# Dense tiles of a graph kernel: which engine makes the wide one-hot and which the narrow one

## The edit

ScalarE now makes the wide one-hot `kr` by the square and the relu, in place and without the weight. VectorE makes the narrow one-hot `lw` and multiplies the weight into it. The two biases are kept with the other sign, the buffer `sq` goes, and ScalarE waits for 17 steps of VectorE's setup in place of 11 before its first square, which now waits for the matmul that frees its slot of `kr`.

```diff
-    CONST_STEPS = 11
+    CONST_STEPS = 17
-                sq = sb(st, "sq_d", [P, 4, P])
-  step(dve.scalar_tensor_tensor(nlo[:, :], src_i[:, :], float(P), sci[:, 0:ND], ALU.mult, ALU.subtract))
+  step(dve.scalar_tensor_tensor(low_c[:, :], src_i[:, :], -float(P), sci[:, 0:ND], ALU.mult, ALU.add))
...
-  step(dve.tensor_scalar(key[:, :], key[:, :], far[:, :], None, ALU.add))
+  step(dve.tensor_scalar(nkey[:, :], nkey[:, :], far[:, :], -1.0, ALU.add, ALU.mult))
 # VectorE
-                        def key_rows(t):
-
-                            n = NB * dense_w[dense_of[t]]
+                        def low(t):
                             if t >= 4:
                                 dve.wait_ge(d_mm, t - 3)
-                            dve.tensor_scalar(kr[:, t % 4, 0:n], iotaK[:, 0:n], key[:, t:t + 1], w_c[:, t:t + 1],
-                                              ALU.is_equal, ALU.mult).then_inc(d_kr, 1)
+                            dve.tensor_scalar(lw[:, t % 4, :], iotaK[:, 0:P], low_c[:, t:t + 1], w_c[:, t:t + 1],
+                                              ALU.is_equal, ALU.mult).then_inc(d_lw, 1)
 # ScalarE
                         def square(t):
-                            if t >= 4:
-                                act.wait_ge(d_lw, t - 3)
-                            act.activation(sq[:, t % 4, :], iotaK[:, 0:P], ACT.Square, bias=nlo[:, t:t + 1]).then_inc(d_sq, 1)
-
-                        def low(t):
-
-                            act.wait_ge(d_sq, t + 1)
+                            n = NB * dense_w[dense_of[t]]
                             if t >= 4:
                                 act.wait_ge(d_mm, t - 3)
-                            act.activation(lw[:, t % 4, :], sq[:, t % 4, :], ACT.Relu, bias=1.0, scale=-1.0).then_inc(d_lw, 1)
+                            act.activation(kr[:, t % 4, 0:n], iotaK[:, 0:n], ACT.Square, bias=nkey[:, t:t + 1]).then_inc(d_sq, 1)
+
+                        def key_rows(t):
+                            n = NB * dense_w[dense_of[t]]
+                            act.wait_ge(d_sq, t + 1)
+                            act.activation(kr[:, t % 4, 0:n], kr[:, t % 4, 0:n], ACT.Relu, bias=1.0, scale=-1.0).then_inc(d_kr, 1)
...
                                 if t + 1 < ND:
                                     square(t + 1)
-                                low(t)
+                                key_rows(t)
```

More of the change, by code:

```diff
@@ L218, in build @@
         relP = sb(first_layer, "relP", [P, n_tiles - ND])
-        key = sb(first_layer, "key", [P, ND])
-        nlo = sb(first_layer, "nlo", [P, ND])
+        nkey = sb(first_layer, "nkey", [P, ND])
+        low_c = sb(first_layer, "low_c", [P, ND])
         dense_sum = ExitStack()
@@ L527, in _ @@
                             rel = relS if a1 <= DP else relD
-                            ins = dve.scalar_tensor_tensor(key[:, a0:a1], src_h[:, a0:a1], float(wd), rel[:, a0:a1], ALU.mult, ALU.add)
+                            ins = dve.scalar_tensor_tensor(nkey[:, a0:a1], src_h[:, a0:a1], float(wd), rel[:, a0:a1], ALU.mult, ALU.add)
                         step(ins)
-                        step(dve.tensor_scalar(key[:, :], key[:, :], far[:, :], None, ALU.add))
+                        step(dve.tensor_scalar(nkey[:, :], nkey[:, :], far[:, :], -1.0, ALU.add, ALU.mult))
                         def digits(b):
@@ L616, in _ @@
                             for t in dense_at.get(s, []):
-                                key_rows(t)
+                                low(t)
                             for t in dense_at.get(s - 2, []):
```

## What the kernel has to compute

```python
gathered = edge_val[:, None] * x[edge_col]                     # edge_col = dst, edge_val = weight
agg = jax.ops.segment_sum(gathered, edge_row, num_segments=N_NODES)   # edge_row = src
out = relu(jnp.matmul(agg, kernel) + bias)
x = layernorm(x + out)
# the second layer (messages through an MLP, segment sum, MLP, layernorm) follows
```

## The kernel as it stood

| | value |
|---|---|
| median of 3 runs | 1388.83 us |
| profiled execution, its own time | 1393.28 us |
| its span | 1391.5 us |
| TensorE busy | 1149.9 us (83%) |
| VectorE busy | 790.6 us (57%) |
| ScalarE busy | 635.8 us (46%) |
| GpSimd busy | 805.5 us (58%) |
| L586 VectorE `kr`, 188 times, mean | 469 ns |

### One profiled run, no edit

The page is one execution under the profiler, slowest core; times in us unless marked ns, Lnnn a source line. Parts: engine busy times, 40 slices in busy tenths (PEclk is TensorE's granted clock), DMA queues, the critical chain, the costliest instruction groups (busy, mean ns, idle before and its releaser), DMA issues. The chain is left out here.

```text
span 1391.5 us, 20536 instructions
## 1 busy us (share of the span) xinstructions
PE 1149.9 (83%) x4757; PEld 522.5 (38%) x4757; DVE 790.6 (57%) x2211; ACT 635.8 (46%) x1379; POOL 805.5 (58%) x673
## 2 busy tenths in 40 slices
PE   6257788677898819887999999999988898699996
PEld 5134443333565504332222222222333333255554
DVE  8288899788443235616555555555555565233355
ACT  3235555344332203335666666666666676210001
POOL 1178888767888814337777776777766563113222
PEclk9668889788999959997999999999999999899998
DMA  8767777766888757959999999999999997212110
GB/s 304 267 97 124 113 115 119 136 90 103 125 128 115 94 165 258 349 183 283 299 282 277 263 267 275 281 276 264 273 280 260 247 272 196 79 38 91 53 40 32
DMA packets 150335, 261.31 MB, mean 188 GB/s; under 512 B 22188, under 2 KB 83757, under 8 KB 149436
## 3 DMA queue, kind: packets, MB, share of 16 engines
q0 software_dynamic: 62512, 136.01, 43.9%
q1 hardware_dynamic: 86732, 113.52, 28.3%
q10 hardware_dynamic: 960, 10.35, 1.9%
HBM read 196.69 MB, written 63.11 MB: 187 GB/s over the span
## 5 line engine op out<-in xcount | busy, mean ns | idle before, releaser
L1303 POOL DMA_INDIRECT gat_ma<-A_scratch,sci x392 | 375.7, 958 | 167.0 <-issue 98.0
L1421 PE MATMUL ps_p_ma<-rhs_ma,lhs_ma 128*128 128x512 f32 x784 | 406.8, 629 | 42.4 <-DMA lhs_ma<-in_eaT 22.6
L825 POOL DMA_INDIRECT table_scratch<-msg_q,idx_q x204 | 334.8, 1641 | 112.9 <-issue 53.8
L1386 ACT ACTIVATE gat_ma<-gat_ma 128x512 f32<-128x512 f32 x392 | 240.8, 622 | 160.5 <-DVE gat_ma L1325 157.9
L1325 DVE TENSOR_TENSOR gat_ma<-ps_p_ma,gat_ma 128x512 f32<-128x512 f32 x392 | 259.3, 681 | 1.4 <-PE ps_p_ma L1421 1.1
L1421 PEld LDWEIGHTS ps_p_ma<-rhs_ma,lhs_ma 128*128 128x128 f32 x784 | 124.3, 191 | 280.1 <-DVE gat_ma L1325 138.0
L745 PE MATMUL ps_k_d<-kr_d,lw_d 128*128 128x250 f32 (+3 forms) x376 | 151.7, 524 | 66.5 <-DVE M L601 45.0
L1343 DVE TENSOR_TENSOR sumT<-ps_t_ma,sumT 128x128 f32 x264 | 75.4, 285 | 138.0 <-PE ps_t_ma L1440 135.4
L745 PEld LDWEIGHTS ps_k_d<-kr_d,lw_d 128*128 128x128 f32 x376 | 72.6, 224 | 122.5 <-issue 70.0
L1432 PE MATMUL ps_a_ma<-gat_ma,hot_ma 128*32 128x512 f32 x784 | 105.2, 608 | 6.0 <-ACT gat_ma L1386 6.0
L1372 ACT ACTIVATE sq_ma<-drow_ma,nwin 64x512 f32<-64x512 int32 (+1 forms) x132 | 79.7, 604 | 34.6 <-DMA drow_ma<-in_dst_row 34.4
(11 more groups left out here) (152 smaller groups left out, 1381.5 us busy)
## 6 DMA issues: line engine op xcount, KB each, us to landing
rhs_ma<-B_scratch SPq DMA_DIRECT2D x132, 128.0 KB, 5.7
srow_q<-in_src_row SPq DMA_DIRECT2D x51, 256.0 KB, 4.0
drow_ma<-in_dst_row SPq DMA_DIRECT2D x98, 128.0 KB, 5.6
lhs_ma<-in_eaT SPq DMA_DIRECT2D x98, 128.0 KB, 5.6
table_scratch<-M ACTq DMA_DIRECT2D x3, 3328.0 KB, 15.6
part<-table_scratch SPq DMA_DIRECT2D x15, 640.0 KB, 6.2
win_q<-xk_scratch SPq DMA_DIRECT2D x204, 32.0 KB
A_scratch<-ao SPq DMA_DIRECT2D x25, 256.0 KB, 3.1
```

The lines of the kernel that those rows point to most:

```text
L825: pool.indirect_dma_start(table[table_of[i]][:, :], bass.IndirectOffsetOnAxis(ap=idx[:, s:s + 1], axis=0), msg[:, s, :], None, compute_op= ...
L1303: pool.indirect_dma_start(gat[:, t % NGAT, :], None, A_d[:, :], bass.IndirectOffsetOnAxis(ap=sci[:, t:t + 1], axis=0)).then_inc(m_gat[t % ...
L1386: act.activation(gat[:, t % NGAT, :], gat[:, t % NGAT, :], ACT.Relu).then_inc(m_relu, 1)
L1421: pe.matmul(ps_p[:, t % 4, :], lhs[:, t % (4 * NQ), :], rhs[:, b % 4, :], start=True, stop=True).then_inc(m_prod, 1)
```

## Timing with the edit

Change in run time: -0.38%.

| | before | after |
|---|---|---|
| median of 20 runs each | 1392.38 us (1386.89 to 1396.78) | 1385.93 us (1380.49 to 1392.94) |
| ratio, 95% interval | | 0.9962 (0.9946 to 0.9977), a gain of about 5 us |
| the profiled execution: its own time, span | 1393.28, 1391.5 us | 1391.94, 1390.1 us |
| VectorE busy | 790.6 us | 768.6 us |
| ScalarE busy | 635.8 us | 689.0 us |

VectorE lost 22 us of work, ScalarE gained 53 us, and the kernel gained about 5 us. The profiled execution after is the second slowest of its 20, so its span tells less than the medians do; what it is good for is where in the span time went.

A forecast was written before the change was run, and what follows sets the result against it. GpSimd's scatters were taken to bound 210 to 245 us and VectorE 245 to 315 us. VectorE's saving of 6 us minus 2 us for late message copies gave 4 us: 1388.8 - 4 = 1385 us, range 1374 to 1400 us.

The forecast's parts named there:

- The step that the scatters fill the time up to 245 us: From 210 to 245 us GpSimd's 29.51 us busy and 19 gaps (5.7 us) fill all 35 us; no other engine paces.
- The step that VectorE limits the single tiles: From 245 to 315 us VectorE, 58.5 us busy of 70, is the likely limiter; GpSimd has some 12 us free.
- The size of the saving: From 245 to 315 us VectorE's operation falls from 454 to about 320 ns; 45 tiles at 0.13 us give 6 us.
- The price on ScalarE: ScalarE's two wide rows add 0.27 us a tile at 300 columns, 0.43 us at 400; room enough from 245 to 315 us.
- The 2 us that were taken back for late message copies from 210 to 245 us: 29 tiles add up to 12.5 us to ScalarE's 19.29 of 35 us; late message copies cost 2 us.
- The rival: ScalarE's square waits, message copies start late, each of 124 scatters loses 0.2 us: 1410 us; slower by over 1% had 0.20.

## Afterwards

### Why the prediction was right

Forecast were 1385 us and a gain of 4 us; the measured median is 1385.93 us, and the ratio of 0.9962 (0.9946 to 0.9977) says a gain of 3 to 7.5 us. That the time itself was met within 1 us is luck in part: the forecast started from 1388.8 us, the median of three runs, and over 20 runs the kernel before has 1392.38 us.

The main cause of the outcome is that VectorE's saving counts in the single tiles alone, the 60 that VectorE adds into M one at a time; in the 128 before them, added in pairs, GpSimd's scatters are the limit. With only the single tiles changed the kernel took 0.9947 (0.9924 to 0.9969) of the time before; with only the paired tiles changed it took 1.0004 (0.9978 to 1.0029).

- The step that the scatters fill the time up to 245 us, so that nothing is won there, held. In the kernel before GpSimd was busy or issuing for 137 of 140 us between 105 and 245 us and waited 0.6 us for messages. With scatters of half the rows, and nothing else changed, the 80 scatters beside most of the paired tiles took 151.7 us in place of 161.9. The 13.1 us of work that VectorE lost there became its own wait for earlier scatters to land, 26.9 us in place of 14.5.
- The step that VectorE limits the single tiles held. Leaving its narrow one-hot out of the changed kernel cut the 32 scatters beside them from 71.6 to 63.2 us, GpSimd's wait for messages from 11.8 to 3.0 us and the time of the kernel from 1385.93 to 1379.97 us; halving the scatters in the kernel before left this part at 75.5 us in place of 75.9. What is not parted by any run is the shorter operation from the new order of waits in these tiles; the shorter operation by itself adds up to what was gained, as the next step shows.
- The size of the saving came out near by two errors that cancel. The prediction took 45 tiles at 130 ns, 6 us; its 320 ns for the narrow operation was an estimate without a working, and amounts to 134 ns for 172 columns, 0.78 ns a column. Measured in the single tiles, VectorE's operation fell to 379 ns in the mean, from 461 ns at 300 columns and 485 ns at 325: 82 and 106 ns a tile. The stretch has all 60 single tiles, 32 of 300 and 28 of 325 columns, so 32 x 0.082 + 28 x 0.106 = 5.6 us. The shortest wide operation took 394 ns (at 250 columns) and the shortest narrow one 331 ns: 63 ns for 122 columns, 0.52 ns a column, and the rest of the time does not shrink with the row. The Trainium skill ("VectorE: DVE Perf Modes", The perf-mode tier table) lists this kind of operation on fp32 in SBUF in its 2x mode, 1227 ns for 2,048 elements. By the trace's shortest times 2,048 columns would take 331 + 1,920 x 0.52 = 1329 ns, an estimate, 8% above that figure.
- The price on ScalarE was right: 0.27 us a tile at 300 columns and 0.43 us at 400 were forecast, 977 - 695 = 0.28 us and 1145 - 695 = 0.45 us were measured. From 250 to 400 columns the square grew from 499 to 622 ns, 0.82 ns a column. The Trainium skill ("ScalarE: Activation LUTs", What ACT_TABLE_LOAD costs) gives 280 ns + 0.833 ns a column for an activation with a bias per partition. By that an estimate for 400 columns is 613 ns; the trace agrees to 9 ns.
- The 2 us that were taken back for late message copies from 210 to 245 us are not confirmed and not excluded. GpSimd's wait for these copies from 105 to 245 us went from 0.6 to 0.3 us. With ScalarE's rows cut to 128 columns the kernel took 0.9956 (0.9928 to 0.9985) of the time before, against 0.9962 (0.9946 to 0.9977) for the full change: what ScalarE's rows cost lies between nothing and some 5 us.
- The rival, message copies late at each scatter and 1410 us, did not come about (its own 124 x 0.2 us make 25 us and 1414 us). ScalarE was busy for 29.49 of 35 us at the most, from 210 to 245 us, and GpSimd waited no longer for its copies than before: 12.6 us in place of 16.2 from 110 to 340 us.

### What to carry to other kernels

Moving work off an engine that is 90% busy is worth something only in the stretch where nobody else is full: look at each stretch for the engine whose busy time, issue gaps included, fills it, and count the saving only where that is the relieved engine. VectorE's one-hots shrank by 188 x (469 - 379) ns = 17 us, and that gave 5 us here, because two thirds of the tiles run beside scatters that fill GpSimd. Splitting the change by tiles, as with the single and the paired ones, is the cheapest proof of where its gain sits, and here it shows that the wide rows need only move to ScalarE in the single tiles.

### What the runs showed of the hardware

A scatter of 64 rows holds GpSimd almost as long as one of 128: over all 204 its median is 1397 ns in place of 1543 ns, 146 ns for half the rows, with the same 0.3 us of issue behind it, while the DMA engines' share from 105 to 245 us fell from 0.78 to 0.54. The distance from the start of one scatter to the next, behind the last dense tile, tells the same: 122.0 / 64 = 1.91 us with whole scatters and 113.2 / 64 = 1.77 us with half ones. At these two sizes nine tenths of the time of such a scatter on GpSimd does not depend on its rows.
